# A fused model on one core: head sums and window weights by TensorE products, tanh and exponents under the projections, biases of the last experts by their shares

### What does this kernel compute?

```python
def attn0(x, ...):                    # H = 4 heads, P = 32 phases, Wn = 5 windows
    ao = (gelu(off_in @ hop_w1 + hop_b1) @ hop_w2 + hop_b2).reshape(B, L, H, P + 1)
    center = jnp.tanh(ao[..., :P]) * PI
    width = jax.nn.sigmoid(ao[..., -1:]) * 2 + 0.1
    weights = jnp.exp(-0.5 * deltas ** 2 / (width ** 2 + 1e-06))
    off_ph = center[:, :, :, None, :] + deltas[..., None] * 0.1
    oc, os_ = (jnp.cos(off_ph), jnp.sin(off_ph))
    qc = (pce * oc - pse * os_)       # turned by the position's phases
    qs = (pse * oc + pce * os_)
    ...                               # retrieved, linear in qc and qs
    head_out = (retrieved * weights).sum(windows) / (weights.sum(windows) + 1e-06)
    mh_out = head_out.mean(axis=heads)
    key_ph = jnp.tanh(x @ cpe_w + cpe_b) * PI
    gate = jax.nn.sigmoid(gelu(x @ sg_w1 + sg_b1) @ sg_w2 + sg_b2)
    gv = values * gate
    gate_cum = jnp.clip(jnp.cumsum(gate, axis=1), 1.0, None)
    ...                               # key part, divided by sqrt(gate_cum) * sqrt(P)
def ffn1(x, ...):                     # 8 experts, 2 of them chosen
    ...
    for e in range(E):
        h = gelu(xn @ W1[e] + b1[e])
        y = y + (h @ W2[e] + b2[e]) * w_full[..., e, None]
```

### Which lines change?

The tanh of widths, gates and angles, the absolute values and the exponents of the weights are made chunk by chunk inside the projections (the last chunk or two at the start of the phase stage). The sum of the five windows is made by TensorE with diagonal matrices of the windows' cosines and sines, and the sum over heads by products with the identity, 16 of them for a pair of chunks, into one bank; VectorE then turns both sums with two products and one addition. GpSimd scales the keys. Products of ones ("spin") stand between TensorE's steps. The order of three small steps of the recall changes. In the last experts the biases come from one product of the transposed shares with a block diagonal of b2, which VectorE adds to h; the splitting of b2 into three parts after the first experts goes; and the sums over experts stand later in VectorE's order.

```diff
+def tanh_widths(S, N, c):
+
+    tiles = slice(c * CH, c * CH + CH)
+    N(S.width[:, tiles, :], S.proj[:, tiles, AO:ST].rearrange("p b (h f) -> p b h f", f=HP)[:, :, :, P], ACT.Tanh, scale=0.5)
+    return N(S.gate[:, tiles], S.proj[:, tiles, GT], ACT.Tanh, scale=0.5)
+
+
+def tanh_angles(S, N, c):
+
+    tiles = slice(c * CH, c * CH + CH)
+    return N(S.proj[:, tiles, AO:CT], S.proj[:, tiles, AO:CT], ACT.Tanh)
+
+
+def size_angles(S, N, c):
+
+    tiles = slice(c * CH, c * CH + CH)
+    return N(S.cosn[:, tiles, :], S.proj[:, tiles, AO:CT], ACT.Abs)
+
+
+def exponents(S, V, st, c):
+
+    tiles = slice(c * CH, c * CH + CH)
+    w = S.width[:, tiles, :]
+    wv = w.rearrange("p b h -> p (b h)")
+    st.do(V.tensor_scalar(S.gate[:, tiles], S.gate[:, tiles], 0.5, 0.5, ALU.mult, ALU.add))
+    st.mark("gate")
+    st.do(V.tensor_scalar(w, w, 1.1, None, ALU.add))
+    st.do(V.tensor_tensor(w, w, w, ALU.mult))
+    st.do(V.tensor_scalar(w, w, 1e-6, None, ALU.add))
+    st.do(V.reciprocal(wv, wv))
+    st.do(V.tensor_tensor(S.wexp[:, c * CH * NH:(c + 1) * CH * NH, :], bc(wv.unsqueeze(2), [128, CH * NH, NW]),
+                          bc(S.nhd2[:, :].unsqueeze(1), [128, CH * NH, NW]), ALU.mult))
+
+
+def gate_values(nc, S, c):
+
+    tiles = slice(c * CH, c * CH + CH)
+    return nc.gpsimd.tensor_tensor(S.gv[:, tiles, :], S.proj[:, tiles, VL:GT], bc(S.gate[:, tiles].unsqueeze(2), [128, CH, D]),
+                                   ALU.mult)
+
+
 def project_stage(nc, S, A):
...
+            def constants():
+                for k in range(2):
+                    for w in range(NW):
+                        V.tensor_scalar(S.turn_w[:, k, w, :], S.ident[:, :], S.dcs[:, k, w:w + 1], None, ALU.mult)
+                    V.tensor_copy(S.turn_p[:, k, k, :], S.pcs[:, 0, :])
+                V.tensor_scalar(S.turn_p[:, 0, 1, :], S.pcs[:, 1, :], -1.0, None, ALU.mult)
+                V.tensor_copy(S.turn_p[:, 1, 0, :], S.pcs[:, 1, :])
...
+                if c >= 2:
+                    width_st.start(dve, c - 2)
+                    dve.wait_ge(widths_tanhed, c - 1)
+                    exponents(S, V, width_st, c - 2)
+                    width_st.end()
...
+                if c >= 2:
+                    width_st.after(pool, "gate", c - 2)
+                    gate_values(nc, S, c - 2)
...
+                if before:
+                    act.wait_ge(proj_added, 2 * c)
+                    tanh_widths(S, N, c - 1).then_inc(widths_tanhed, 1)
+                    act.wait_ge(widths_tanhed, c)
+                    tanh_angles(S, N, c - 1).then_inc(angles_tanhed, 1)
+                    act.wait_ge(angles_tanhed, c)
+                    size_angles(S, N, c - 1)
 
...
-        t_c = sb("t_c", [128, 2, 2 * CH, NH * P])
-        t_s = [sb(f"t_s{k}", [128, 2, 2 * CH, NH * P]) for k in range(2)]
-        r_c = sb("r_c", [128, 2, 2 * CH, P])
-        r_s = sb("r_s", [128, 2, 2 * CH, P])
...
+        terms = sb("terms", [128, 2, 4, T2, HOP])
+        rot = sb("rot", [128, 2, 2, T2, P])
...
-        def combine(eng, st, t, hop, t4, al, first, second, op):
-
-
-            st.done(eng.tensor_tensor(t4(t, 0), hop(first[0]), al(first[1]), ALU.mult))
-            st.do(eng.tensor_tensor(t4(t, 1), hop(second[0]), al(second[1]), ALU.mult))
-            st.do(eng.tensor_tensor(t[:, 0, :, :], t[:, 0, :, :], t[:, 1, :, :], op))
-            st.do(eng.tensor_tensor(t[:, 0, :, 0:2 * P], t[:, 0, :, 0:2 * P], t[:, 0, :, 2 * P:4 * P], ALU.add))
-            return eng.tensor_tensor(t[:, 0, :, 0:P], t[:, 0, :, 0:P], t[:, 0, :, P:2 * P], ALU.add)
+        sum_bank = lambda i: S.ps[i % 2]
+        along_bank = lambda k: S.ps[2 + k]
+        gate_bank = S.ps[4]
+        spin_bank = S.ps[5]
+        two = lambda i: slice(i * T2, i * T2 + T2)
+        hop = lambda ap: ap.rearrange("p b (h f) -> p b h f", f=P)
+        hop_in = lambda ap: ap.rearrange("p b (h f) -> p b h f", f=HP)[:, :, :, 0:P]
+        weight = lambda k, tiles: bc(along[:, k, :].rearrange("p (b h) -> p b h", h=NH)[:, tiles, :].unsqueeze(3),
+                                     [128, tiles.stop - tiles.start, NH, P])
...
+            dve.wait_ge(windows_summed, 1)
             for k in range(2):
-                pre.done(V.tensor_tensor(wprod[:, k, :, :], wexp[:, :, :], bc(S.dcs[:, k, :].unsqueeze(1), [128, B * NH, NW]),
-                                         ALU.mult))
+                pre.done(V.tensor_tensor(along[:, k, :], along_bank(k)[:, 0:B * NH], wsum[:, :], ALU.mult))
+            pre.done(V.scalar_tensor_tensor(along[:, 2, :], along_bank(1)[:, 0:B * NH], -1.0, wsum[:, :], ALU.mult, ALU.mult))
+            pre.mark("weights")
             pre.wait()
-            for k in range(2):
-                pre.done(V.reduce_sum(along[:, k, :], wprod[:, k, :, :], AX.X))
-            pre.wait()
-            for k in range(2):
-                pre.done(V.tensor_tensor(along[:, k, :], along[:, k, :], wsum[:, :], ALU.mult))
-            pre.wait()
-            dve.wait_ge(rooted, 1)
-            pre.mark("weights")
-            def turn(i, ts):
...
+
+            def multiply(i):
+                dve.wait_ge(sined, i + 1)
+                if i >= 2:
+                    dve.wait_ge(summed, i - 1)
+                V.tensor_tensor(hop(terms[:, i % 2, 1]), hop(sinn[:, two(i), :]), weight(2, two(i)), ALU.mult).then_inc(made, 1)
+                dve.wait_ge(cosed, i + 1)
+                V.tensor_tensor(hop(terms[:, i % 2, 0]), hop_in(S.cosn[:, two(i), AO:ST]), weight(0, two(i)), ALU.mult).then_inc(made, 1)
+                half = slice(i * T2, i * T2 + CH)
+                V.tensor_tensor(hop(terms[:, i % 2, 3, 0:CH]), hop_in(S.cosn[:, half, AO:ST]), weight(1, half), ALU.mult).then_inc(made, 1)
+
+            def turn(i):
+                dve.wait_ge(summed, i + 1)
+                if i >= 1:
+                    dve.wait_ge(rows_made, i)
                 for k in range(2):
-                    turn(j * 2 + k, t_s[k])
+                    V.tensor_tensor(rot[:, k, :, :, :], sum_bank(i)[:, :].rearrange("p (a b f) -> p a b f", a=2, f=P),
+                                    bc(S.turn_p[:, k, :, :].unsqueeze(2), [128, 2, T2, P]), ALU.mult).then_inc(turned, 1)
+                dve.wait_ge(turned, 2 * (i + 1))
+                V.tensor_tensor(S.qk_rows[:, two(i), 0:2 * P].rearrange("p b (k f) -> p k b f", f=P), rot[:, :, 0, :, :],
+                                rot[:, :, 1, :, :], ALU.add).then_inc(rows_made, 1)
+
+            multiply(0)
+            for i in range(1, NT):
+                multiply(i)
+                turn(i - 1)
+            turn(NT - 1)
...
+            G.memset(power[:, :], -0.5).then_inc(powered, 1)
+            pre.after(pool, "gate 6")
+            gate_values(nc, S, NCH - 2)
+            pre.after(pool, "exponents")
+            gate_values(nc, S, NCH - 1)
+            pool.wait_ge(powered, 1)
             pre.after(pool, "gate sum")
-            G.tensor_tensor(kscale[:, :], kscale[:, :], power[:, :], ALU.pow).then_inc(rooted, 1)
-            pre.after(pool, "gate")
-            G.tensor_tensor(S.gv[:, :, :], S.proj[:, :, VL:GT], bc(gate[:, :].unsqueeze(2), [128, B, D]),
-                            ALU.mult).then_inc(gated, 1)
+            G.tensor_tensor(kscale[:, :], kscale[:, :], power[:, :], ALU.pow).then_inc(powered, 1)
+            pool.wait_ge(powered, 2)
             pre.after(pool, "weights")
...
-                st.after(pool, "turned", j * 2 + 1)
+            for i in range(NT):
+                pool.wait_ge(sined, i + 1)
+                if i >= 2:
+                    pool.wait_ge(summed, i - 1)
+                G.tensor_tensor(hop(terms[:, i % 2, 2]), hop(sinn[:, two(i), :]), weight(0, two(i)), ALU.mult).then_inc(pool_made, 1)
+                pool.wait_ge(cosed, i + 1)
+                half = slice(i * T2 + CH, i * T2 + T2)
+                G.tensor_tensor(hop(terms[:, i % 2, 3, CH:T2]), hop_in(S.cosn[:, half, AO:ST]), weight(1, half), ALU.mult
+                                ).then_inc(pool_made, 1)
+                pool.wait_ge(keyed, 2 * (i + 1))
+                G.tensor_tensor(S.qk_rows[:, two(i), 2 * P:4 * P], S.qk_rows[:, two(i), 2 * P:4 * P],
+                                bc(kscale[:, two(i)].unsqueeze(2), [128, T2, 2 * P]), ALU.mult)
...
+            M = nc.tensor.matmul
+
+            def spin(n):
+
+                for _ in range(n):
+                    M(spin_bank.rearrange("p (k t) -> p k t", t=T), S.ones_bf[:, :],
+                      bc(S.ones_bf[:, :].unsqueeze(1), [128, CH, T]), start=True, stop=True)
+
+            spin(6)
+            pre.after(pe, "exponents")
+            M(gate_bank[:, 0:B], S.triC[:, :], S.gate[:, :], start=True, stop=True).then_inc(gates_summed, 1)
+            spin(4)
+            pe.wait_ge(exped, 1)
+            for k in range(2):
+                for w in range(NW):
+                    last = M(along_bank(k)[:, 0:B * NH], S.turn_w[:, k, w, :], S.wexp[:, :, w], start=(w == 0), stop=(w == NW - 1))
```

(167 more changed lines are left out.)

98 lines of the change are left out of this document (19 added, 79 removed).

### What did one profiled run look like?

How to read it: one execution, slowest core, us unless ns; L and a number is a source line. 1 busy time by engine, 2 the same in 40 slices (tenths; PEclk the granted TensorE clock), 3 DMA queues, 4 the chain that set the end, 5 groups by cost and what they waited for, 6 DMA issues and landing times. The chain is left out here.

```text
span 701.8 us, 11982 instructions
## 1 busy us (share of the span) xinstructions
PE 466.5 (66%) x4157; PEld 336.5 (48%) x4157; DVE 500.2 (71%) x1692; ACT 239.2 (34%) x453; POOL 241.9 (34%) x324
## 2 busy tenths in 40 slices
PE   1687996000067574422599979676867669999997
PEld 0467675000055463311478964244434435777676
DVE  7796334799946778887468982689889644666766
ACT  1222333930034232120134430445445435444440
POOL 3110330786400074767056627775640000000000
PEclk9999998555567677655589998789799879999998
DMA  5450000000099000000056631110000000000000
GB/s 181 81 221 35 1 1 1 0 0 0 0 173 191 2 27 17 26 24 26 2 122 149 144 71 26 27 26 16 17 17 1 2 1 1 8 8 16 9 8 15
DMA packets 62617, 29.78 MB, mean 42 GB/s; under 512 B 48379, under 2 KB 59419, under 8 KB 61918
## 3 DMA queue, kind: packets, MB, share of 16 engines
q1 hardware_dynamic: 58462, 24.83, 15.0%
q0 software_dynamic: 4096, 4.20, 2.3%
HBM read 17.47 MB, written 11.54 MB: 41 GB/s over the span
## 5 line engine op out<-in xcount | busy, mean ns | idle before, releaser
L1263 POOL DMA_INDIRECT slot_x<-qk_rows,slot_u x64 | 62.4, 975 | 87.5 <-DVE slot_u L1188 68.9
L1828 POOL DMA_INDIRECT yg<-slot_y,slot_u x64 | 62.5, 977 | 28.4 <-issue 18.8
L2224 PE MATMUL banks<-w,hid 128*128 128x64 f32 x512 | 65.1, 281 | 0.0
L2224 PEld LDWEIGHTS banks<-w,hid 128*128 128x128 f32 x512 | 60.7, 195 | 7.2 <-issue 7.2
L2112 DVE TENSOR_TENSOR parts<-banks,share 128x512 f32<-128x512 f32 x32 | 34.4, 1074 | 36.3 <-PE banks L2224 36.3
L1276 PE MATMUL banks<-ident,qk_rows 128*128 128x128 f32 x32 | 6.0, 318 | 74.7 <-PEq L815 74.5
L2284 ACT ACTIVATE hid<-banks,b 128x512 f32<-128x512 f32 x64 | 40.3, 684 | 34.8 <-PE banks L2215 34.8
L1657 POOL COPY w1e<-w 64x128 f32 x128 | 37.5, 293 | 40.2 <-issue 18.5
L1276 PEld LDWEIGHTS banks<-ident,qk_rows 128*128 128x128 f32 x32 | 4.1, 165 | 75.4 <-issue 74.8
L1632 DVE TENSOR_SCALAR hidT<-banks,b1T 128x128 f32<-128x128 f32 x128 | 36.1, 343 | 4.5 <-PE banks L1541 3.3
L2215 PE MATMUL banks<-x4T,w 64*128 64x512 f32 x128 | 35.9, 640 | 0.2 <-ACT hid L2284 0.2
(11 more groups left out here) (388 smaller groups left out, 1246.7 us busy)
## 6 DMA issues: line engine op xcount, KB each, us to landing
slot_x<-zeros SPq DMA_DIRECT2D x4, 1024.0 KB, 9.0
w<-in_w SPq DMA_DIRECT2D x2, 2048.0 KB, 14.0
xs<-slot_x SPq DMA_DIRECT2D x32, 128.0 KB, 2.5
slot_y<-ys SPq DMA_DIRECT2D x32, 128.0 KB, 2.0
x_bc<-in_x SPq DMA_DIRECT2D x1, 1536.0 KB, 10.0
slot_x<-qk_rows,slot_u POOLq DMA_INDIRECT x64, 2.2
yg<-slot_y,slot_u POOLq DMA_INDIRECT x64, 2.5
out_h<-acc SPq DMA_DIRECT2D x8, 128.0 KB, 2.0
```

The costliest lines, as they stand in the source:

```text
L1263: nc.gpsimd.indirect_dma_start(A["slot_x"], bass.IndirectOffsetOnAxis(ap=S.slot_u[:, j, b:b + 1], axis=0), S.xn[:, b, :], None).then_inc(s ...
L1828: nc.gpsimd.indirect_dma_start(yg[:, j, b, :], None, A["slot_y"], bass.IndirectOffsetOnAxis(ap=S.slot_u[:, j, b:b + 1], axis=0)).then_inc( ...
L2224: last = M(y_bank(k)[:, D * e:D * e + D], hid[:, r, e, T * k:T * k + T], S.w2_1[:, e, :], start=False, stop=(e == E1 - 1))
```

### How fast was the old version?

| | |
|---|---|
| median of 3 runs | 704.32 us (703.94 to 705.39) |
| the profiled execution | 703.52 us, span 701.8 us |
| projections, phases | up to 118 us, 118 to 194 us |
| last experts | from 573 us to the end |
| busy, PE / VectorE / ScalarE / GpSimd | 466.5 / 500.2 / 239.2 / 241.9 us |
| TensorE's clock, 40 slices | 9999998555567677655589998789799879999998 |

### Did it help?

The kernel now needs 6.8% less time.

The kernel after takes 657.05 us (median of 4 runs, 653.95 to 659.0) against 704.13 us before: ratio 0.9325, 95% interval 0.9284 to 0.9366, or 47 us less.

The account below looks back on a forecast made before the run. The prediction took elementwise work of VectorE and GpSimd to bound the last 59 us of the phase stage. Its terms, 19 + 8 + 2 + 3 = 32 us off, gave 672 us, range 657 to 690.

Parts of the forecast that it names:

- the split of b2 and the routing order give 3 us: Bias split and routing order: together 3 us off, added to the last stage's net 2 us.
- elementwise work bounds the pairs of chunks, before and after: Last 59 us of the phase stage: elementwise work bounds it, VectorE busy 57.4 us; 59 become 40, 19 us off.
- VectorE and GpSimd take turns, 9.3 us a pair after the change: Phase stage pairs: work of both engines adds, 9,728 elements in 14.8 us before, 6,144 in 9.3 us after.
- the drain: End of the phase stage: a drain of 3 us on top of 37 us for four pairs.
- the 17 us ahead of the pairs lose 8: Phase stage ahead of the pairs: tanh of seven chunks moves under the projections, GpSimd's power stays; some 8 of 17 us go.
- TensorE might stay at half clock and turn the change into a loss: Phase stage: TensorE stays at 0.50 clock despite fillers, 59 us become 87, about 724 us in all; chance of slower 0.03.
- the last stage gains 2 us: Last stage: 32 bias products leave TensorE, 8 us counted; transpose, product and wait per chunk return most, net 2 us.

Follow-up runs that it names:

- the eighth: The kernel before with only the projection and phase stages of the kernel after: 679.44 us, ratio to before 0.9629.

### Why the prediction had the direction right and the gain a third too small

The prediction added four gains: 19 us in the elementwise work of the four pairs of chunks, 8 us ahead of it in the phase stage, 2 us in the last experts, and 3 us for the split of b2 and the routing order; 32 us in all, 672 us, range 657 to 690. The measured gain is 47 us.

The main cause of the 47 us is the phase stage, which went from 76.0 to 45.8 us. With the projections and the phase stage of before put back the kernel took 683.3 us, 26.3 us more than the kernel after; with those two stages alone changed it took 679.4 us, 25.2 us less than before. The second cause is an order: with TensorE's bias products behind the routing put back behind the next transpose, and nothing else, the kernel took 666.45 us, 9.4 us more, and this stretch took 26.7 us instead of 17.7.

**That the split of b2 and the routing order give 3 us: this is the step that failed.** The bias products behind the routing alone gave 9 us, the recall 4.5: 13.5 in place of the 3, with which the sum would have been 42.5 us off and the forecast 662 us. The old loop was a ring of two engines: transpose of chunk c+2, products of c, VectorE's addition, and only then VectorE's next combination, on which the next transpose waited; 3.46 us a chunk. With the products first each engine has its work ready: 1.74 us. The prediction did not read that stretch at all. It is visible in the kernel before as 26.7 us in which TensorE is busy 14.2 us, VectorE 13.3, GpSimd 6.9 and ScalarE 3.1, and in which VectorE waits 12.3 us for TensorE's products and TensorE 11.7 us for VectorE's combinations.

Of the recall's 4.5 us, 2 to 3.5 us come from the new phase stage ahead of it (with the old orders the recall takes 126.5 or 126.7 us behind the new stage and 130.2 behind the old, with the new orders 124.9 to 126.2 and 128.2) and at most 2 us from the orders, which is little more than the 1.3 us by which traces of the same orders differ. What the new stage hands on is most likely TensorE's clock: with the same code of the recall behind the old and the new stage, 20 us of the part in which the gain arises ran at a granted clock of 0.74 and 1.00. No run changed the clock alone, so this is read from two traces and not shown by an experiment.

The stage of the first experts, behind which the split of b2 went, took 69.6 us in both traces with the split and 67.4 to 69.2 us in the five comparable ones without it, with 5 us less work for VectorE: 0.4 to 2 us, and no run removed the split alone.

**That elementwise work bounds the pairs of chunks, before and after: right, but after the change only just.** TensorE's head sums run without gaps for 29.3 us and look like the new bound. They are not: with half of these products left out the phase stage took 42.2 us instead of 45.8, and 3.5 of these 3.6 us were the wait ahead of the last turn. A busy engine without gaps was following an engine that had waits of its own. But in the trace of the kernel with the bias order put back, whose phase stage is the same code, TensorE was granted full clock later, the sums took 30.85 us and the stage 48.3.

**That VectorE and GpSimd take turns, 9.3 us a pair after the change: the term was too large.** It divided all elements, 6,144 a partition and pair, by the old rate of 9,728 in 14.8 us. The four pairs took 35.9 us from the first multiplication (129.15 us) to the end of the stage. The third turn ended 28.75 us after that start; then came 4.75 us of waiting for TensorE, the last turn of 2.0 us and 0.3 us to the end. The work of the four pairs is thus 28.75 and 2.0, 30.8 us or 7.7 a pair, and the drain 5.1 us where the forecast had 3. 1,024 of the 6,144 elements are read from the bank, and those products do not take turns: two of them take 1.27 us beside a GpSimd operation of 1.91 us that isn't lengthened either. The other 5,120 at the old rate are 7.8 us. The Trainium skill has this as a rule, on the page "SBUF — State Buffer", section "Who interferes with whom": a VectorE instruction with two SBUF inputs contends with a GpSimd instruction that reads SBUF, one with at most one SBUF input, outside the modes that use both ports, does not. The trace agrees: 1.10 us against 0.69 us alone for the addition with two such inputs, 1.27 against 1.29 us for two products with one. The 59 us of the pairs became 36, not 40.

**That the 17 us ahead of the pairs lose 8: right in kind, 6.6 measured** (17.0 to 10.4 us, with 0.7 us more in the projections, whose last chunk now ends on VectorE's exponents). GpSimd's power of the gate sums, 5.45 us, stayed, and beside it ran TensorE's diagonal products for the windows, 4.78 us, for which VectorE waited 2.92 us.

**That TensorE might stay at half clock and turn the change into a loss: it did not, and not thanks to the fillers.** With all 16 filler products left out the kernel took 655.75 us, no more than with them (657.05), and the phase stage 45.9 us against 45.8. With and without them the sums began at a granted clock of 0.50 and were at 1.00 from 138 us on, while TensorE worked without a pause. The fillers even stand in the way: the weights of the windows reached VectorE 9.0 us after the start of the stage without them, 9.3 us with them, and 10.2 us in the trace with the stage of 48.3 us, where four of them took 1.89 us instead of 1.03.

**That the last stage gains 2 us: right.** It went from 128.3 to 126.2 us; the other traces with the new last stage have 124.4 to 126.0, and one more with the old has 129.5. The 32 spread bias products, 12.3 us by their records, gave way to a product of the shares of 5.6 us and a transpose of 2.2 us by theirs, with 2.0 us of waiting.

Of the 15 us by which the forecast gain of 32 fell short, the two stretches behind the phase stage (bias products and recall) are 10.5 (13.5 measured, 3 forecast), the phase stage is 2.5 (29.5 against 27, the projections taken off); the remaining 2 are within the scatter of the whole time, which is 5 us from run to run in the kernel after.

### What carries over to other kernels?

Before a diff is priced, read every stretch that it touches, small reorderings too: a stretch that is much longer than the busy time of any engine in it, with two engines that name each other as releasers, is a ring, and moving one step ahead in one engine's order can be worth as much there as a rewrite elsewhere. When work leaves VectorE for TensorE, the results come back through PSUM, and reading them from there cost no turn with GpSimd here: count only the instructions with both inputs in SBUF. Fillers for the clock deserve one run without them.

### What did the runs show of the hardware that was not expected?

The grouped attention has the same code in all eight kernels. Its length goes with TensorE's granted clock in it: 151.3 to 153.7 us at 0.87 to 0.81 in seven profiled executions, and 158.6 us at 0.77 in the eighth. So some 2 us of a kernel's time, and 6 to 7 in that one execution, came from a stage that the change doesn't touch, which is why a difference of a few us was read from the stretch and not from the total.
